# Softplus by one ScalarE function, five of sixteen B products on GpSimd, residual sums by accumulating transfers

**Trace summary.** One profiled execution on the slowest core, in us unless ns is written; L12 is line 12 of the kernel. 1 busy time (PEld: TensorE's weight loads), 2 busy tenths in 40 slices (PEclk: granted clock), 3 DMA queues, 4 the chain that ended last, 5 costly groups with the idle time before them and its releaser, 6 DMA issues. The chain is left out here.

```text
span 1011.0 us, 9248 instructions
## 1 busy us (share of the span) xinstructions
PE 849.2 (84%) x2387; PEld 396.8 (39%) x2387; DVE 916.7 (91%) x984; ACT 752.5 (74%) x1252; POOL 888.6 (88%) x423
## 2 busy tenths in 40 slices
PE   6587788889989898998989898998989899787673
PEld 3233333344444444344434434443434444333242
DVE  4689999999999999999999999999999999999931
ACT  4775867777978878787877878797787878674646
POOL 0379899999999999999999999999999999999731
PEclk9889999999999999999999999999999999989887
DMA  2534444444443545444454544535353545445200
GB/s 68 180 129 147 162 159 162 145 147 158 153 162 124 190 150 164 143 160 148 149 182 140 171 144 140 175 136 179 125 180 126 162 141 159 146 142 173 70 11 31
DMA packets 55894, 144.91 MB, mean 143 GB/s; under 512 B 5114, under 2 KB 22562, under 8 KB 55842
## 3 DMA queue, kind: packets, MB, share of 16 engines
q1 hardware_dynamic: 54466, 144.30, 43.4%
q10 hardware_dynamic: 1376, 0.03, 0.1%
HBM read 139.08 MB, written 5.24 MB: 143 GB/s over the span
## 5 line engine op out<-in xcount | busy, mean ns | idle before, releaser
L311 POOL TENSOR_TENSOR prod<-h,bc 128x1024 f32<-128x1024 f32 x256 | 601.8, 2368 | 50.3 <-DVE h L709 50.2
L709 DVE TENSOR_TENSOR_SCAN h<-da,dbu 128x512 f32<-128x512 f32 x512 | 597.6, 1208 | 28.1 <-ACT da L554 28.1
L762 PE MATMUL y_acc<-prod,ident 128*128 128x512 f32 x1024 | 498.8, 620 | 36.2 <-POOL prod L311 36.1
L554 ACT ACTIVATE da<-dt,neg_a 128x512 f32<-128x512 f32 x512 | 350.2, 686 | 216.1 <-DVE h L709 214.7
L762 PEld LDWEIGHTS y_acc<-prod,ident 128*128 128x128 f32 x1024 | 195.8, 200 | 275.7 <-issue 194.0
L637 DVE TENSOR_TENSOR dbu<-dtu_ps,bc 128x1024 f32<-128x1024 f32 x205 | 246.4, 1202 | 2.2 <-issue 2.2
L820 PE MATMUL misc<-hT,tap_wT 128*128 128x512 f32 (+3 forms) x256 | 124.2, 603 | 3.8 <-ACT hT L376 3.3
L317 POOL TENSOR_TENSOR dbu<-dtu,bc 128x1024 f32<-128x1024 f32 x47 | 112.5, 2393 | 0.0
L820 PEld LDWEIGHTS misc<-hT,tap_wT 128*128 128x128 f32 x256 | 47.9, 192 | 69.8 <-issue 54.3
L303 POOL TENSOR_TENSOR shift<-neg_mean,r 128x16 f32<-128x16 f32 x22 | 5.8, 262 | 57.4 <-ACT r L397 57.4
L758 PE MATMUL y_acc<-xz,diag_d 128*128 128x512 f32 x64 | 32.4, 630 | 23.5 <-DVE yg L648 23.5
(11 more groups left out here) (102 smaller groups left out, 864.9 us busy)
## 6 DMA issues: line engine op xcount, KB each, us to landing
bc<-bc_scratch SPq DMA_DIRECT2D x128, 1024.0 KB, 5.4
xr<-in_L_attn_x SPq DMA_DIRECT2D x16, 256.0 KB, 3.3
out<-o SPq DMA_DIRECT2D x16, 256.0 KB, 5.1
bc_scratch<-low SPq DMA_DIRECT2D x16, 64.0 KB, 5.0
h<-in_L_attn_in_proj_w SPq DMA_DIRECT2D x1, 256.0 KB, 3.7
h<-in_L_attn_out_proj_w SPq DMA_DIRECT2D x1, 128.0 KB
h<-in_L_ffn_W_r SPq DMA_DIRECT2D x1, 64.0 KB
h<-in_L_ffn_W_k SPq DMA_DIRECT2D x1, 64.0 KB
```

Source lines behind the costliest of these rows:

```text
L311: nc.gpsimd.tensor_tensor(prod[:, t % PROD_RING], h[:, t % H_RING], c_row(t), ALU.mult).then_inc(prod_made, 1)
L554: nc.scalar.activation(da[:, half], dt[:, u % 2, half], ACT.Exp, scale=neg_a[:, half, s:s + 1]).then_inc(da_made, 1)
L709: nc.vector.tensor_tensor_scan(h[:, t % H_RING, half], da[:, half], dbu[:, t % DBU_RING, half], 0.0, ALU.mult, ALU.add).then_inc(scanned, 1)
L762: last = nc.tensor.matmul(y_acc[:, half], ident[:], prod[:, t % PROD_RING, half], start=False, stop=(s == S - 1))
```

**Starting point.**

| | us |
|---|---|
| median of 3 runs | 1010.87 (1010.06 to 1013.69) |
| profiled execution | 1012.78, its span 1011.0 |
| VectorE busy (DVE) | 916.7 (91%) |
| GpSimd busy (POOL) | 888.6 (88%) |
| TensorE busy (PE) | 849.2 (84%), mean granted clock 0.957 |
| ScalarE busy (ACT) | 752.5 (74%) |

**Reference program.**

```python
# Mamba block, on h = layernorm(layernorm(x)) * gamma + beta; 256 inner channels, 16 states
xin, z = split(h @ in_proj_w.T)
xc = silu(causal_conv4(xin) + conv_b)
dt, B, C = split(xc @ x_proj_w.T, [8, 24])
dt = softplus(dt @ dt_proj_w.T + dt_proj_b)
dA  = exp(dt[..., None] * -exp(A_log))
dBu = (dt * xc)[..., None] * B[:, :, None, :]
hs = scan(hs[l] = dA[l] * hs[l-1] + dBu[l])
y = (einsum(hs, C) + xc * D) * silu(z)
attn = h0 + y @ out_proj_w.T               # h0 = layernorm(x)
x1 = x + layernorm(attn)                   # first residual sum
# channel mix on f = layernorm(x1)
k = relu(mix(f, mu_k) @ W_k) ** 2
o = sigmoid(mix(f, mu_r) @ W_r) * (k @ W_v)
out = x1 + layernorm(o)                    # second residual sum
```

**Change tried.** Softplus becomes one ScalarE function, read straight from the two PSUM banks, between a load of its table set and a load of the set for exp and ln; the passes that made it before are gone. GpSimd makes dBu for five states of each unit instead of three. Both residual sums leave GpSimd's arithmetic: its queue issues an accumulating transfer from SBUF to SBUF. Some places in the table move, and the waits follow.

```diff
-POOL_STATES = (0, 4, 7)
+POOL_STATES = (0, 3, 6, 9, 12)
...
-    "x_load": (-64, 0), "bc_store": (-13, 0), "out_store": (66, 0),
+    "x_load": (-64, 0), "bc_store": (-13, 0), "out_store": (70, 0),
...
-    "soft_gap": (-10, 0), "soft_sum": (-9, 0), "dt_sum": (-6, 0), "dtu": (-5, 0), "x1_add": (30, 0), "out_add": (65, 0),
+    "dtu": (-6, 0), "x1_add": (29, 0), "out_add": (69, 0),
...
-    "soft_exp": (-12, 1), "soft_ln": (-11, 0), "soft_lin": (-11, 1), "soft_relu": (-7, 1), "dtu_copy": (-2, 1),
-    "x1_scale": (28, 1), "f_scale": (43, 1), ...
-    "tanh": (48, 1), "o_scale": (62, 1),
+    "z_out1": (-17, 0), "silu": (-16, 1), "low": (-14, 0), "soft": (-12, 1), "dtu_copy": (-2, 1),
+    "x1_scale": (25, 0), "f_scale": (43, 0), ...
+    "tanh": (48, 1), "o_scale": (67, 0),
...
+        def x1_ready(engine, u):
+            if u >= 0:
+                engine.wait_ge(x1_made[u % 2], 16 * (u // 2 + 1))
...
         # GpSimd
                 u = unit_at("dtu", t)
                 if u is not None and u > 0:
-                    pool.wait_ge(dt_made, u + 1)
+                    dt_ready(pool, u)
                     pool.wait_ge(silu_made, u + 1)
                     wait(pool, dtu_copied, u)
+                    wait(pool, dbu_pool, pool_made(S * u - 1))
...
                     x_ready(pool, u)
-                    nc.gpsimd.tensor_tensor(x1[:, u % X1_RING], x1[:, u % X1_RING], xr[:, u % X_RING],
-                                            ALU.add).then_inc(x1_made, 1)
+                    nc.gpsimd.dma_start(x1[:, u % X1_RING], xr[:, u % X_RING],
+                                        accum_op=ALU.add).then_inc(x1_made[u % 2], 16)
...
                     pool.wait_ge(o_scaled, u + 1)
-                    nc.gpsimd.tensor_tensor(o[:, u % 2], o[:, u % 2], x1[:, u % X1_RING],
-                                            ALU.add).then_inc(out_made, 1)
+                    x1_ready(pool, u)
+                    nc.gpsimd.dma_start(o[:, u % 2], x1[:, u % X1_RING],
+                                        accum_op=ALU.add).then_inc(out_made[u % 2], 16)
...
         # ScalarE; the passes of dt_out, soft_exp, soft_ln, soft_lin and soft_relu are taken out
+                u = unit_at("soft", t, slot)
+                if u is not None:
+                    if u > 0:
+                        nc.scalar.preload_act_table_set(SOFTPLUS_SET)
+                    wait(act, dtu_made, u - 1)
+                    for half in range(HALVES):
+                        evacuate(f"dt{half}", u, dt[:, u % 2, half], ACT.Softplus, bias=dt_bias[:, half:half + 1])
+                    nc.scalar.preload_act_table_set(EXP_LN_SET)
...
         # VectorE, first unit only
-            def first_softplus():
...
+            def first_dtu():
+                dt_ready(dve, 0)
                 dve.wait_ge(silu_made, 1)
                 nc.vector.tensor_tensor(dtu[:], dt[:, 0], xz[:, 0, 0], ALU.mult).then_inc(dtu_made, 1)
```

More of the change, by code:

```diff
@@ L12 @@
 SILU_TANH_SET = "silu_and_others"
+SOFTPLUS_SET = "softplus"
 P = 128
@@ L43 @@
 AT = {
-    "x_load": (-64, 0), "bc_store": (-13, 0), "out_store": (66, 0),
-    "soft_gap": (-10, 0), "soft_sum": (-9, 0), "dt_sum": (-6, 0), "dtu": (-5, 0), "x1_add": (30, 0), "out_add": (65, 0),
+    "x_load": (-64, 0), "bc_store": (-13, 0), "out_store": (70, 0),
+    "dtu": (-6, 0), "x1_add": (29, 0), "out_add": (69, 0),
     "hn": (-26, 0), "ht": (-24, 0), "conv_out0": (-21, 0), "conv_out1": (-19, 0), "z_out0": (-18, 0),
-    "z_out1": (-17, 0), "silu": (-16, 1), "low": (-14, 0), "dt_out0": (-13, 0), "dt_out1": (-12, 0),
-    "soft_exp": (-12, 1), "soft_ln": (-11, 0), "soft_lin": (-11, 1), "soft_relu": (-7, 1), "dtu_copy": (-2, 1),
-    "x1_scale": (28, 1), "f_scale": (43, 1), "ft": (45, 1), "key_out": (47, 0), "key_sq": (47, 1),
-    "tanh": (48, 1), "o_scale": (62, 1),
+    "z_out1": (-17, 0), "silu": (-16, 1), "low": (-14, 0), "soft": (-12, 1), "dtu_copy": (-2, 1),
+    "x1_scale": (25, 0), "f_scale": (43, 0), "ft": (45, 1), "key_out": (47, 0), "key_sq": (47, 1),
+    "tanh": (48, 1), "o_scale": (67, 0),
     "bn_front": (-48, 2), "gate_y": (18, 2), "take_v": (21, 0), "bn_attn": (22, 0), "bn_mid": (33, 0),
@@ L68 @@
     ("z_out1", 1): (1, 0), ("silu", 1): (1, 1), ("xproj", 1): (2, 1), ("low", 1): (3, 0), ("bc_store", 1): (4, 0),
-    ("dt0", 1): (3, 1), ("dt1", 1): (4, 0), ("dt_out0", 1): (4, 0), ("dt_out1", 1): (5, 0), ("soft_exp", 1): (5, 1),
-    ("soft_ln", 1): (6, 0), ("soft_lin", 1): (6, 1), ("soft_gap", 1): (7, 0), ("soft_sum", 1): (8, 0),
-    ("soft_relu", 1): (10, 1), ("dt_sum", 1): (11, 0), ("dtu", 1): (12, 0), ("dtu_copy", 0): (1, 0),
+    ("dt0", 1): (3, 1), ("dt1", 1): (4, 0), ("soft", 1): (5, 0), ("dtu_copy", 0): (1, 0),
     ("log_var", 1): (-23, 0), ("rstd", 1): (-23, 1),
 }
-FIRST_SILU, FIRST_SOFTPLUS = (-19, 1), -5
+FIRST_SILU, FIRST_DTU = (-19, 1), -5
 FRONT_WEIGHTS, REST_WEIGHTS, TURN_REST, FIRST_Z_OUT = -46, -30, -24, -18
@@ L102, in pool_makes_at @@
 def pool_makes_at(t):
-    return [made for made in (t + POOL_AHEAD, t + POOL_AHEAD - 1)
-            if 0 <= made < STEPS and by_pool(made) and (made == S) == (made != t + POOL_AHEAD)]
+    made = t + POOL_AHEAD
+    return [made] if 0 <= made < STEPS and by_pool(made) else []
 def by_pool(t):
@@ L175, in mamba_sandwich @@
         low = sb("low", [P, L])
-        soft_e = sb("soft_e", [P, HALVES, L])
-        soft_w = sb("soft_w", [P, HALVES, L])
-        soft_l = sb("soft_l", [P, HALVES, L])
         dt = sb("dt", [P, 2, HALVES, L])
@@ L221, in mamba_sandwich, with out_ready @@
         hn_made, silu_made = sem("hn_made"), sem("silu_made")
-        abs_made, e_made, lw_made = sem("abs_made"), sem("e_made"), sem("lw_made")
-        sum_made, gap_made, gap_cut, dt_made = sem("sum_made"), sem("gap_made"), sem("gap_cut"), sem("dt_made")
         dtu_made, dtu_copied = sem("dtu_made"), sem("dtu_copied")
-        first_silu, first_ln, first_soft = sem("first_silu"), sem("first_ln"), sem("first_soft")
+        first_silu = sem("first_silu")
         da_made, dbu_dve, dbu_pool = sem("da_made"), sem("dbu_dve"), sem("dbu_pool")
         scanned, prod_made, y_added, y_gated = sem("scanned"), sem("prod_made"), sem("y_added"), sem("y_gated")
-        x1_scaled, x1_made, f_made = sem("x1_scaled"), sem("x1_made"), sem("f_made")
-        key_squared, o_scaled, out_made = sem("key_squared"), sem("o_scaled"), sem("out_made")
+        x1_scaled, f_made = sem("x1_scaled"), sem("f_made")
+        x1_made = [sem(f"x1_made{i}") for i in range(2)]
+        key_squared, o_scaled = sem("key_squared"), sem("o_scaled")
+        out_made = [sem(f"out_made{i}") for i in range(2)]
         def x_ready(engine, u):
             engine.wait_ge(x_in[u % X_RING], 16 * (u // X_RING + 1))
+        def x1_ready(engine, u):
+            if u >= 0:
+                engine.wait_ge(x1_made[u % 2], 16 * (u // 2 + 1))
+        def out_ready(engine, u):
+            if u >= 0:
+                engine.wait_ge(out_made[u % 2], 16 * (u // 2 + 1))
         def bc_ready(engine, t):
@@ L236, in bc_ready, with dt_ready @@
             engine.wait_ge(bc_in[g % BC_RING], 16 * (g // BC_RING + 1))
+        def dt_ready(engine, u):
+            for half in range(HALVES):
+                engine.wait_ge(drained[bank_of(f"dt{half}", u)], count_of(f"dt{half}", u))
         def b_row(t):
@@ L249, in load_x @@
             def load_x(u):
-                wait(sp, x1_made, u - X_RING + 1)
+                x1_ready(sp, u - X_RING)
                 sp.dma_start(xr[:, u % X_RING], x_units[u]).then_inc(x_in[u % X_RING], 16)
@@ L287, in _ @@
                 if u is not None:
-                    sp.wait_ge(out_made, u + 1)
+                    out_ready(sp, u)
                     sp.dma_start(out_units[u], o[:, u % 2]).then_inc(out_stored[u % 2], 16)
@@ L413, in side_work @@
                     evacuate("xproj", u, low[:], ACT.Identity)
[L414 to L424, removed]
-                if u is not None:
[L426 to L440, removed]
+                u = unit_at("soft", t, slot)
+                if u is not None:
+                    if u > 0:
+                        nc.scalar.preload_act_table_set(SOFTPLUS_SET)
+                    wait(act, dtu_made, u - 1)
+                    for half in range(HALVES):
+                        evacuate(f"dt{half}", u, dt[:, u % 2, half], ACT.Softplus, bias=dt_bias[:, half:half + 1])
+                    nc.scalar.preload_act_table_set(EXP_LN_SET)
                 u = unit_at("hn", t, slot)
@@ L459, in side_work @@
                     rstd(p)
[L460 to L463, removed]
                 u = unit_at("dtu_copy", t, slot)
@@ L474, in side_work @@
                     act.wait_ge(drained[bank_of("outproj", u)], count_of("outproj", u))
-                    wait(act, out_made, u - X1_RING + 1)
+                    out_ready(act, u - X1_RING)
                     normalize(x1[:, u % X1_RING], v, u + 4, 0, x1_scaled)
@@ L478, in side_work @@
                 if u is not None:
```

(18 more changed lines are left out.)

**Estimate beforehand.** VectorE's scan was taken to set the pace, GpSimd almost level: 53.8 us work plus 2.2 us waiting makes a 56.0 us unit, 2.0 us less. Over 16 units, 1011 - 32 + 4 = 983 us, range 966 to 1000 us.

**Effect.** The kernel now needs 3.8% more time.

The changed kernel takes 1050.6 us (median of 4 runs, 1046.9 to 1051.3) against 1010.77 us in the same comparison: the ratio is 1.0381, 95% interval [1.0349, 1.0413]. It is 3.8% slower where 983 us had been forecast.

What follows compares the result with a forecast made beforehand.

Steps and rivals of the forecast that it cites:

- Two products fewer on VectorE, 2.4 us a unit: Steady unit: two of thirteen B products leave VectorE, 2 x 1.203 = 2.4 us, so it needs about 53.8 us.
- GpSimd at 53 to 54 us, so not in the way: Steady unit: GpSimd goes from 55.99 to 51.0 us plus issuing two transfers, so 53 to 54 us.
- The guess of 1 to 1.5 us for issuing a transfer: GpSimd's queue, each unit: issuing each of two residual transfers costs 1 to 1.5 us, priced by no row.
- holds back da, so I let VectorE's 2 us of waiting stay: ScalarE's softplus block: two table loads of 1.28 us delay da, so VectorE's wait stays about 2 us a unit.
- The residual transfers could land late, 2.5 us a unit, as the way to the slow side: VectorE's x1 statistics: 2.5 us stall plus 0.8 us from table loads, unit 59.3 us, kernel 1036 us; chance of slower 0.07.
- Start and end, a net loss of 4 us: Kernel's ends: shorter first softplus, but both transfers lengthen the last unit's chain by some us each; net loss 4 us.
- the expected 32 us: Steady part: unit falls from 58.0 to about 56.0 us, 2.0 us less, giving 32 us over 16 units.

**Why the prediction was wrong.**

The forecast was 983 us, faster; the kernel took 1050.6 us instead of 1010.8.

The main cause: softplus now reads two PSUM banks that TensorE needs, and reads them only behind a table load. Everything outside the scan shares two banks. The output projection of the unit must wait until softplus has read the first dt bank, and VectorE waited 19.7 us in six units for that projection, 3.3 us a unit, where the kernel before had no such wait. With the two banks copied out at their old places and softplus and both loads kept, that wait was 3.7 us and the kernel 1018.8 us: 32 of the some 38 us came back by this edit alone. With relu in place of softplus and no loads, the banks still held, some 30 us came back, and 1.3 us a unit of that wait stayed. So most of the loss takes both, a held bank and a load ahead of its reader; the held bank alone leaves a smaller wait.

Point by point:

- *Two products fewer on VectorE, 2.4 us a unit.* As work, right: VectorE's busy time fell from 56.19 to 53.95 us. As time, wrong: in the kernel with the dt banks copied out early and the statistics of x1 taken five steps later, giving GpSimd three products again instead of five cost 13 us, not 36. The product of state 3 had filled part of the time in which ScalarE does silu and tanh between two table loads: without it and without the statistics of x1 VectorE waited 2.55 us there for da, with three products on GpSimd again 1.42 us, and in the kernel before 0.76 us.
- *GpSimd at 53 to 54 us, so not in the way.* Right: 52.9 us of a unit of 60.0, and it waited for VectorE's scans, 33.6 us in six units. The guess of 1 to 1.5 us for issuing a transfer was a little high: GpSimd's next pass began 0.6 us after an issue.
- *The two table loads around softplus stand in a block that "holds back da, so I let VectorE's 2 us of waiting stay".* This step failed. It priced the block of table loads by what it does to da. VectorE's waits went from 2.0 to 6.6 us a unit, and the wait for da of the softplus block was not among them: without the two loads VectorE's wait for da stayed at 5.6 us in six units. What the block held was the input it had not yet read. The table of places showed it: dt in both banks from steps 2 and 3, softplus at slot 1 of step 4, the projection at slot 0 of step 4.
- *The residual transfers could land late, 2.5 us a unit, as the way to the slow side.* The wait was there, 2.4 us a unit, but its price was smaller. Taking the statistics five steps later brought 15 us back with the banks held and 5 us (1018.8 to 1013.9) with them freed, not 38: under it lay the wait for da, 2.55 us at the same place once the transfer was out of the way. A wait that is named in the profile can hide the one that would have come next.
- *Start and end, a net loss of 4 us.* Too large by some 3 us: of ScalarE's table loads for silu and tanh the second came 7.0 us earlier than before, the stretch from the seventeenth to the end took 7.7 us more, and 33 of the 34 us between the profiled spans lie between these two loads.

Where the expected 32 us went: 13 us is what the two products are worth here. The kernel mended by both edits (banks copied out early, statistics of x1 later) was level with the one before, at a ratio of 1.0005 [0.9988, 1.0023], and VectorE waited 4.0 us a unit in it instead of 2.0. With three products on GpSimd again it was 13 us above the kernel before, so the rest of the change, even mended, cost about what the two products gave. Choosing other states for GpSimd, so that VectorE keeps work for ScalarE's blocks, cut the wait at the silu block from 2.55 to 1.44 us but made ScalarE wait 2.2 us for a small GpSimd result queued behind one product more, and the kernel was 0.4% slower than with the first choice. An order that turns the freed work into speed was not found, and whether there is one stays open.

**What to carry to other kernels.**

When a pass is moved later or behind a table load, ask what its input holds: a PSUM bank is held until the last reader is done, and the next product in that bank waits with it. Copy out first, then change tables. And price a wait by what lies under it: of some 38 us that a late transfer showed, 5 to 15 were to be had, because the next input was not ready either.

**What the runs showed of the hardware.**

The accumulating transfer of 256 KB from SBUF to SBUF was slower to land than a plain load of the same size. Transfers in the profile of the changed kernel (KB each, median us from issue to landing):

```profile
xr<-in_L_attn_x SPq DMA_DIRECT2D x16, 256.0 KB, 2.9
x<-xr POOLq DMA_DIRECT2D x16, 256.0 KB, 7.5
o<-x POOLq DMA_DIRECT2D x16, 256.0 KB, 4.8
```

By the Trainium skill, "DMA: Bandwidth & Descriptors", section "Anatomy of one DMA — SWDGE (gpsimd) path", a transfer on this queue takes about 2.0 us plus its bytes over 436 GB/s; an estimate from that page is 2.6 us for 256 KB. The trace shows more for the accumulating kind, 7.5 and 4.8 us, and the measurement decides; why the two of one size differ was not tried. The issue itself took GpSimd little: after the one at 608.73 us in the run with the banks copied out and the statistics later its next pass began at 609.34, 0.6 us later.

A table load took 1.28 us and the pass behind it began at once (589.51 and 590.80 us in the changed kernel). The Trainium skill, "ScalarE: Activation LUTs", section "What ACT_TABLE_LOAD costs", has the same 1283 ns but adds a drain of about 1380 ns to each switch; no such gap stands in this trace.

TensorE's granted clock fell after some of its waits, and its part in the loss was small. One stretch of the changed kernel, the four matmuls that open the sum of the next unit (length, busy us, granted clock, DMA share, GB/s):

```profile
core 0: us, PE busy (x) PEld busy (x) DVE busy (x) ACT busy (x) POOL busy (x), PEclk, DMA share, GB/s
584.87:588.30 3.43, 3.43 (x4) 1.49 (x5) 3.43 (x5) 1.12 (x2) 3.43 (x2) 0.51 0.48 174
```

After 2.54 us without work these four ran at a granted clock of 0.51, the lower level of 1.2 GHz, and took 3.6 us. One unit earlier, after the same 2.54 us, they took 1.96 us, as they did in the kernel before after a wait of 1.41 us, at a clock of 1.00. It did not delay the projection here: TensorE was through with its other work at 590.2 us and stood 1.42 us until softplus had read the bank, and a unit at a clock of 1.00 lasted 60.05 us, one at 0.97 60.04 us. In two of the six units the projection itself ran at 0.50 after 3.1 us without work; it took 3.75 us instead of 2.02, VectorE waited 4.43 us for it instead of 2.70, and these units lasted 61.7 and 61.9 us. In the whole profiled execution that happened twice, some 3.5 us of the 34.
